# Routing of a mixture-of-experts kernel cut into finer pieces, its start-up loads moved, and a bfloat16 table of down weights made in DRAM

### What does this kernel compute?

```python
def ffn(h):                                            # h: tokens x 1024
    scores = sigmoid(h @ router_weight.T)              # 32 experts in 4 groups
    grp = top2_sum(scores + bias, by group)            # the best 2 groups stay
    topk_idx = top_k(where(group kept, scores + bias, 0), 4)
    topk_w = 2.5 * scores[topk_idx] / sum(scores[topk_idx])
    mixed = sum_k topk_w[k] * (silu(h @ gate_e.T) * (h @ up_e.T)) @ down_e.T   # I = 512
    shared = (silu(h @ sgate.T) * (h @ sup.T)) @ sdown.T                       # I = 1024
    return mixed + shared

x = x + 0.5 * ffn(layernorm(x))
x = x + causal_attention(layernorm(x))                 # one head of 128
x = x + 0.5 * ffn(layernorm(x))
```

### What does the change do?

Three things change. VectorE's routing is cut into steps that are issued ahead of the steps of the shared expert's blocks; the ranks come after block 1 instead of block 0, the one-hot tables in the fourth and fifth blocks, the slot lists after the fifth. The first load of the shared expert's weights moves from the wait for x to behind the fifteenth tile of the first layer norm, and no longer stands ahead of the constants. GpSimd copies the down weights of the 32 experts from the float32 input to a bfloat16 table in DRAM, 17 after the first shared load, 8 after the second pass's shared load, and 7 near the end of the third layer norm; in the second pass the down weights are loaded from that table.

```diff
@@ build_program
+    wcache = nc.dram_tensor("wcache", [NR * 128, 4096], BF16, kind="Internal").ap()
@@ pe_shared
-                    if a == 0 and nt in (1, 2):
-                        for t in range(8 * nt - 8 + 2 * c, 8 * nt - 6 + 2 * c):
+                    q = IC * (NNT * a + nt) + c
+                    if 12 <= q < 20:
+                        for t in range(2 * q - 24, 2 * q - 22):
                             pe_rows(te, inv, t)
...
-                if a == 0 and nt == 0:
+                if a == 0 and nt == 1:
                     pe_rank(te, inv)
@@ dve_select, dve_weigh and dve_place are cut into functions, with the same instructions
-    def dve_select(v, dv, inv):
+    def dve_select_groups(v, dv, inv):
...
+    def dve_select_best(v, dv):
...
+    def dve_select_index(v, dv):
+        v.wait_ge(dv.sem, dv.n)
...
+    def dve_select_mask(v, dv):
...
-    def dve_weigh(v, dv, inv):
+    def dve_weigh_pick(v, dv):
...
+    def dve_weigh_norm(v, dv):
...
-    def dve_place(v, dv, inv):
+    def dve_place_offsets(v, dv, inv):
...
+    def dve_place_tokens(v, dv):
...
+    def dve_place_split(v, dv):
...
+    def dve_route_step(v, dv, inv, q):
+        if q == 0:
+            dve_select_groups(v, dv, inv)
+        elif q == 1:
+            dve_select_best(v, dv)
+        elif q == 3:
+            dve_select_index(v, dv)
+        elif q == 4:
+            dve_select_mask(v, dv)
+        elif q == 5:
+            dve_weigh_pick(v, dv)
+        elif q == 6:
+            dve_weigh_norm(v, dv)
+        elif q == 8:
+            dve_place_offsets(v, dv, inv)
+        elif q == 9:
+            dve_place_tokens(v, dv)
+        elif q == 10:
+            dve_place_split(v, dv)
+        elif 12 <= q < 20:
+            for t in range(2 * q - 24, 2 * q - 22):
+                dve_onehot(v, dv, inv, t)
@@ dve_shared
                 for c in range(IC):
                     i = IC * blk_ + c
-                    if a == 0 and nt in (1, 2):
-                        for t in range(8 * nt - 8 + 2 * c, 8 * nt - 6 + 2 * c):
-                            dve_onehot(v, dv, inv, t)
+                    dve_route_step(v, dv, inv, IC * (NNT * a + nt) + c)
...
-                if a == 0 and nt == 0:
-                    dve_weigh(v, dv, inv)
-                    dve_place(v, dv, inv)
-                elif a == 0 and nt == 2:
+                if a == 1 and nt == 0:
                     dve_slots(v, dv, inv)
@@ dve_program
-            dve_select(v, dv, inv)
@@ pool_setup
         g.dma_start(out=rwT[:, :], in_=rw_in).then_inc(S["s_rw"], 16)
-        g.wait_ge(S["s_x3"], 16)
-        for a in range(2):
-            g.dma_start(out=wT_sb[2 * a][:, :], in_=wsh_in[a]).then_inc(S[f"w_sh{a}"], 16)
@@
+    def pool_convert(g, lo, hi):
+        for e in range(lo, hi):
+            g.dma_start(out=wcache[128 * e:128 * (e + 1), :],
+                        in_=wch[1][128 * e:128 * (e + 1), :]).then_inc(S["w_cv"], 16)
+
-    def pool_sp_w(g, k, bound, part):
+    def pool_sp_w(g, inv, k, bound, part):
         b = k % NL
         j = PL * b + k // NL
+        src = wcache if inv == 1 and part == 1 else wch[part]
         g.indirect_dma_start(
-            out=wL[b][:, WCOL[part][0]:WCOL[part][1]], out_offset=None, in_=wch[part],
+            out=wL[b][:, WCOL[part][0]:WCOL[part][1]], out_offset=None, in_=src,
@@ pool_sparse
+            if inv == 1 and k == 0:
+                g.wait_ge(S["w_cv"], 16 * NR)
...
             for a in range(2):
                 g.dma_start(out=wT_sb[2 * a][:, :],
                             in_=wsh_in[a]).then_inc(S[f"w_sh{a}"], 16)
+            pool_convert(g, 17, 25)
+            g.wait_ge(S["ln_x"], 3 * TT - 2)
+            pool_convert(g, 25, NR)
@@ pool_program
         pool_setup(g)
+        g.wait_ge(S["ln_x"], TT - 2)
+        for a in range(2):
+            g.dma_start(out=wT_sb[2 * a][:, :], in_=wsh_in[a]).then_inc(S[f"w_sh{a}"], 16)
+        pool_convert(g, 0, 17)
```

More of the change, by code:

```diff
@@ L38 @@
     "rt_mm", "rt_sg", "rt_sel", "rt_rk", "rt_ab", "rt_r", "rt_row",
-    "w_sh0", "w_sh1",
+    "w_sh0", "w_sh1", "w_cv",
     "sh_g", "sh_u", "sh_act", "sh_mul", "sh_d", "sh_acc",
@@ L536, in dve_select @@
         v.wait_ge(dv.sem, k)
+    def dve_select_best(v, dv):
+        sfc3 = sfc.rearrange("p (g j) -> p g j", j=8)
+        rt1_3 = rt1.rearrange("p (g j) -> p g j", j=8)
+        m1, m2, cnt, gs = (g_[:, :] for g_ in gsm)
+        v.wait_ge(dv.sem, dv.n)
         gs3 = gs.rearrange("p (t g) -> p t g", g=4)
@@ L563, in dve_select @@
             k = dv(v.max(out=mx8[:, 8 * t:8 * (t + 1)], in_=rt1[:, 32 * t:32 * (t + 1)]))
-        v.wait_ge(dv.sem, k)
+    def dve_select_index(v, dv):
+        v.wait_ge(dv.sem, dv.n)
         for t in range(TT):
@@ L1021, in pool_sparse @@
                 pool_sp_x(g, inv, XB - 1, bound)
-            pool_sp_w(g, k, bound, 0)
-            pool_sp_w(g, k, bound, 1)
+            pool_sp_w(g, inv, k, bound, 0)
+            if inv == 1 and k == 0:
+                g.wait_ge(S["w_cv"], 16 * NR)
+            pool_sp_w(g, inv, k, bound, 1)
         pool_sp_x(g, inv, XB, bound)
@@ L1030, in pool_sparse @@
                 g.wait_ge(S["sp_u"], J + 1)
-                pool_sp_w(g, m + NL, bound, 0)
+                pool_sp_w(g, inv, m + NL, bound, 0)
             if m >= 1:
@@ L1034, in pool_sparse @@
                     g.wait_ge(S["sp_d"], 2 * J)
-                    pool_sp_w(g, m - 1 + NL, bound, 1)
+                    pool_sp_w(g, inv, m - 1 + NL, bound, 1)
                 pool_sp_out(g, inv, m - 1, bound)
```

### Where does the old version spend its time?

One profiled execution on the slowest core, in us unless ns is written; L12 is line 12 of the kernel. 1 busy time (PEld: TensorE's weight loads), 2 busy tenths in 40 slices (PEclk: granted clock), 3 DMA queues, 4 the chain that ended last, 5 costly groups with the idle time before them and its releaser, 6 DMA issues.

```text
span 2714.9 us, 30485 instructions; the slowest of 8 cores (2612.6 to 2714.9 us)
## 1 busy us (share of the span) xinstructions
PE 1767.1 (65%) x9739; PEld 839.2 (31%) x9739; DVE 918.6 (34%) x1599; ACT 526.3 (19%) x846; POOL 792.3 (29%) x800
## 2 busy tenths in 40 slices
PE   0478956666888977623475689676567876877600
PEld 0233323333444433311223233333233433433300
DVE  1575311111222222158647763211112211222166
ACT  0500111111222222113235001111112211222100
POOL 2001034434555544310000010344245544554200
PEclk9989988888998988866775799888789888988855
DMA  9202389999988999977601013799998679989698
GB/s 207 73 1 49 56 150 185 199 202 191 205 173 169 192 196 198 181 217 265 152 8 55 1 35 67 160 185 200 193 183 183 129 152 169 173 161 192 166 305 295
DMA packets 128360, 425.88 MB, mean 157 GB/s; under 512 B 60609, under 2 KB 60737, under 8 KB 110034
## 3 DMA queue, kind: packets, MB, share of 16 engines
q0 software_dynamic: 102288, 331.66, 62.4%
q1 hardware_dynamic: 25922, 92.28, 10.1%
HBM read 1361.18 MB, written 117.44 MB: 545 GB/s over the span
## 4 chain that ended last, share of the span: by engine, by line
DMA 42%; PE 34%; DVE 13%; issue 6%; POOL 2%; ACT 1%; another core or an unknown queue 1%; DVEq 0%; SPq 0%; POOLq 0%; ACTq 0%
DMA wT<-wch,idxwi 31%; PE pa L341 7%; PE pa L350 7%; PE pb L325 5%; DMA wT<-pout_d 4%; DVE x_sb L798 4%; PE pb L287 4%; PE pa L271 3%; PE pa L261 3%; DMA xfm<-wch,idxwi 3%; DMA xln<-xln_d,rowi 3%; PE pb L302 2%; DMA x_sb<-x 1%; DVE bnscr L490 1%; PE pb L311 1%
## 5 line engine op out<-in xcount | busy, mean ns | idle before, releaser
L341 PE MATMUL pa<-wT,xgT 128*128 128x512 bf16 x1152 | 336.3, 445 | 367.4 <-DMA wT<-wch,idxwi 362.4
L771 DVE COPY hfm<-pb 128x512 bf16<-128x512 bf16 x192 | 81.6, 425 | 1059.0 <-PE pb L311 1055.1
L988 POOL DMA_INDIRECT xln<-xln_d,rowi x96 | 98.6, 1027 | 781.0 <-DVE rowi L722 475.0
L996 POOL DMA_INDIRECT wT<-wch,idxwi x288 | 286.4, 995 | 134.6 <-issue 53.0
L341 PEld LDWEIGHTS pa<-wT,xgT 128*128 128x128 bf16 x1152 | 120.1, 108 | 555.5 <-issue 477.0
L325 PE MATMUL pb<-wT,hfm 128*128 128x512 bf16 x1152 | 273.4, 380 | 21.7 <-DMA wT<-wch,idxwi 21.6
L350 PE MATMUL pa<-wT,xgT 128*128 128x512 bf16 x1152 | 285.7, 393 | 0.0
L912 ACT ACTIVATE sG<-pa 128x512 bf16<-128x512 f32 x192 | 114.6, 597 | 754.8 <-PE pa L341 754.8
L784 DVE TENSOR_TENSOR sG<-pa,sG 128x512 bf16<-128x512 f32 x192 | 132.8, 691 | 283.0 <-PE pa L350 281.6
L798 DVE SCALAR_TENSOR_TENSOR x_sb<-wT,w4a,x_sb 128x1024 f32<-128x1024 f32 x128 | 164.4, 1284 | 89.5 <-DMA wT<-pout_d 78.9
L902 ACT COPY xfm<-pb 128x512 f32<-128x512 f32 x192 | 112.3, 585 | 307.7 <-PE pb L325 295.0
(11 more groups left out here) (184 smaller groups left out, 2027.5 us busy)
## 6 DMA issues: line engine op xcount, KB each, us to landing
wT<-pout_d SPq DMA_DIRECT2D x32, 2048.0 KB, 10.5
wT<-wsh POOLq DMA_DIRECT2D x4, 3072.0 KB, 28.4
x_sb<-x SPq DMA_DIRECT2D x4, 2048.0 KB, 20.7
xln_d<-xln SPq DMA_DIRECT2D x32, 256.0 KB, 2.0
y<-x_sb SPq DMA_DIRECT2D x16, 512.0 KB, 11.7
wT<-wch,idxwi POOLq DMA_INDIRECT x288
xln<-xln_d,rowi POOLq DMA_INDIRECT x96, 21.8
xfm<-wch,idxwi POOLq DMA_INDIRECT x96
```

The source lines that it names most:

```text
L341: i_ = te.matmul(pGU[k % 2][:, 0:512], xT[:, 128 * kk:128 * (kk + 1)], wL[b][:, 512 * kk:512 * (kk + 1)], start=(kk == 0), stop=(kk == KC ...
L988: g.indirect_dma_start(out=xg[b], out_offset=None, in_=xln_d, in_offset=IndirectOffsetOnAxis(rowi[:, j:j + 1], 0), bounds_check=bound["tok ...
L996: g.indirect_dma_start(out=wL[b][:, WCOL[part][0]:WCOL[part][1]], out_offset=None, in_=wch[part], in_offset=IndirectOffsetOnAxis(idxwi[:, ...
```

### What were the times without the change?

| | us |
|---|---|
| median of 3 runs | 2704.4 |
| lowest and highest run | 2698.37 and 2721.18 |
| the profiled execution's own time | 2716.45 |
| span of its slowest core (core 4), the one shown | 2714.9 |
| spans of the other cores | 2612.6 to 2689.3 |

### Faster or slower?

Run time went down by 5.1%.

The changed kernel takes 2560.75 us (median of 4 runs, 2555.28 to 2588.35), the kernel before 2701.39 us beside it; the ratio is 0.9487, 95% interval 0.9402 to 0.9573. In a second measurement it was 0.9485 (0.9384 to 0.9586). So 5.1% are gained, some 139 us. In some executions the cores of one half of the chip show a lower granted clock and the time is longer; every ratio here, and the times of the experiments, are of the other executions.

What follows compares the result with a forecast made beforehand. The shared expert was taken as bound by TensorE with gaps, the second pass's routed experts as 88% DMA-busy. 2704 - 30 - 50 - 75 gave about 2550 us; likeliest 2555 us, range 2500 to 2620.

Steps and rivals of the forecast that it cites:

- the start: First pass's start: waits for constants and in the layer norm go, shared expert starts near 82 instead of 112 us; about 30 us.
- the routing: Shared expert, both passes: finer VectorE steps close about half of TensorE's gaps, 25 us in each pass, 50 us together.
- the bfloat16 table: Second pass's routed experts: down sets take 3.1 instead of 6.2 us, 105 us less DMA work, counted as 75 us.
- the copies: About 6 to 9 us each; 17 where DMA is at 20%, others beside attention and second shared expert; counted as nothing.
- a casting load costs by the float32 bytes it reads: Down-weight loads: 337 GB/s plain against 196 GB/s in the mostly casting queue; a 2.1 MB down set takes 6.2 us.
- The strongest way to slower: Table saves no DMA time and 17 copies hold back first routed loads by 100 us: 2735 us; slower had chance 0.03.

### Why was the prediction right, and which terms were off?

The prediction was 2555 us as a sum of about 30 us from the start, 50 us from the routing and 75 us from the bfloat16 table, with nothing for the copies. The measured time was 2560.75 us, ratio 0.9487. The main cause is the table. With the table made and not read, the kernel took 0.976 of the time before, so about 74 of the 139 us hang on it. With neither copies nor table, that is with the new start and the new routing alone, it took 0.975, or some 67 us less than before, where the prediction has 80.

**The table, counted at 75 us: right, and for the reason given.** The step was that a casting load costs by the float32 bytes it reads, so that half the bytes are half the DMA time; it came from two queues' rates (337 GB/s plain, 196 GB/s written where most loads cast). It forecast 105 us less DMA work, by some 34 loads, a number that no row shows; the stage's DMA engines were busy for 757 us before and 642 us after, 115 us less. A rival was that the stage is shorter because it begins at another time; with the loads from the input put back and everything else kept it took 848 us, against 860 us before and 792 us after. Another was that the table as such is better to read; with the table in float32 the stage took 857 us, beside 779 us with bfloat16 on the same chip; core for core the bfloat16 table took 60 to 80 us off it. That the 115 us became 68 to 78 us is as was reckoned: TensorE, busy for 615 us of the stage, and waits for gate and up weights (150 us left) now make a larger part of it. The two queues' rates were a rough ground, since each moves other transfers as well, and a load of bfloat16 rows differs from a casting load in two things, the bytes and the cast. Stretches with one kind of transfer are cleaner, here core 4 of the changed kernel: the load of x (plain float32), the shared loads (cast to bfloat16), the copies, the first routed loads.

```profile
10.00:22.00 12.00, 0.60 (x2) 0.49 (x2) 3.73 (x11) 1.69 (x3) 6.30 (x8) 1.00 1.01 328
60.00:100.00 40.00, 21.84 (x207) 11.62 (x208) 17.23 (x72) 8.36 (x10) 6.04 (x13) 1.00 1.02 174
100.00:260.00 160.00, 144.55 (x693) 62.16 (x692) 108.60 (x186) 14.33 (x24) 7.12 (x7) 0.98 0.99 113
260.00:280.00 20.00, 18.73 (x87) 7.98 (x84) 6.05 (x9) 2.39 (x4) 0.00 (x0) 1.00 1.03 173
```

The last column counts the bytes written. With the DMA engines full, the plain load moves 328 GB/s, and the casting load writes 174 GB/s from twice as many bytes, so it reads 348 GB/s: it costs what it reads, and the cast adds nothing that shows. No stretch holds loads of bfloat16 rows alone, so that they cost half is shown by the stage and not by a rate. The copies, which write to DRAM, cost by both ends: 113 GB/s of bfloat16 from twice as many bytes read is 339 GB/s both ways, and in the kernel with a float32 table 167 GB/s from as many read is 334 GB/s. "HBM Reference" of the Trainium skill, section "Specifications (TRN2)", gives about 358 GB/s for a core when both cores of a domain stream; the copies' 334 to 339 GB/s, all 8 cores at work, agree with a bound of that size, if reads and writes share it.

**The start, counted at 30 us: right at its place, a part given back later.** The constants came at 16.8 us instead of 47.9, the layer norm ended near 63 instead of 109 us, and the shared expert began at 79.3 us instead of 112.5: 33 us. With the load put back alone, a wait of 18.5 us in the layer norm was there again, the shared expert began at 111.1 us and the kernel took 0.9603 of the time before, 1.2% more than the changed kernel. But the first routed stage then ended only about 20 us later. So some 12 of the 32 us do not reach the end of that stage; the time alone, 31 us with intervals of some 0.5 and 0.9%, does not tell 20 from 33.

**The routing, counted at 25 us in each pass: right in the second, wrong in the first.** The shared stages did shrink, from 233 us each to 206 and 210 us, by the 50 us forecast. The step that failed is that in the first pass the finer steps close the gaps and that what they close reaches the end. With the routing issued as before and all else kept, the first shared stage took 219 us, not 233: the selection of experts then runs in the 13 us in which TensorE waits for the shared weights, which come later now. So of the two gaps of 13 us the moved load alone closes one. The sum counted that gap once, and at the end of the first shared stage it came out (55 us forecast, 60 us measured: 285.6 against 345.9 us), but half of the routing's share there does not need the finer steps. And the 14 us that they do give there were lost behind: with the routing as before the first routed stage began 14 us later and ended at 1105.5 us, as in the changed kernel (1106.7 us). In the second pass, where the DMA engines have idle time ahead of the routed stage (27% busy), the 23 us stayed.

**The copies, counted at nothing, 6 to 9 us each: too low.** The 17 copies keep the DMA engines full for about 160 us, 9.4 us each, after the shared loads; the share of busy time is 0.99 from 100 to 260 us, when the shared expert has 26 us left. The first routed loads are issued at 225 us and stand behind the copies in the queue. Without any copies the first routed stage took 807 us instead of 819, and in the mean of the eight cores it ended 7 to 17 us earlier. The strongest way to slower that the prediction named, copies that hold back the first routed loads, is thus real, at about 12 us in place of its 100. (Its 2735 us do not follow from its own terms: 2704 - 80 + 100 is 2724.) How much of the 12 us is left at the end of the kernel the times do not show: 0.975 without copies, 0.976 with copies that nobody reads. With copies that write float32 the first shared stage and the wait for the first tokens behind it took 235 to 237 us on every core, 30 us more, and with the gain of the table lost as well the kernel took 0.998 of the time before.

**One loss under three heads.** Start, routing and copies each lack some 12 us in the first pass, and this looks like the same 12 us. The copies end near 260 us whatever TensorE does. With no copies, with the start put back (shared expert done at 320 us) or with the routing put back (300 us) the first routed stage took 806 to 809 us; with the shared expert done at 286 to 290 us, close behind the copies, it took 819 to 821 us, in three profiled executions. That the copies cause all three is read from these lengths; no run takes out the copies together with the start or the routing.

There is also luck in the sum. In the traces of core 4 the changed kernel is 61 us ahead at the end of the first routed stage (1106.7 against 1168.0 us), where the forecast was 55 without a price for the copies. That stage, 821 us, was as long as before, 822 us, although it carries that price: without the copies it took 807 us, for a reason that no run isolates, and some of it may belong to the profiled execution of before, which was 15 us slower than the median.

### What carries over to other kernels?

Weights that are loaded more than once with a cast can be cast once into a DRAM table during a stage whose DMA engines are idle; the later loads then take DMA time by the smaller elements, and the copies' own time has to be compared with the idle stretch and with what stands behind them in the same queue. A gap closed on TensorE is worth its length only if the next stage does not wait for DMA work that ends at the same time regardless; look at the end of that next stage, not at the end of the one that was shortened. Where two parts of a change can each close the same gap, either alone does, so taking one of them out does not bring the gap back.

### What did the runs show of the hardware?

- A load from DRAM that casts float32 to bfloat16 cost by the float32 bytes: with the DMA engines full it wrote 174 GB/s, 348 GB/s read, beside 328 GB/s of a plain float32 load.
- A copy from DRAM to DRAM cost by what it reads and writes together: 9.4 us for 2.1 MB of float32 to 1.05 MB of bfloat16, against an estimate of 6.2 us by the read bytes alone (2.1 MB at the 337 GB/s of the plain transfers).
- A closed gap gives back a little more than its length. Before, the eight matmuls behind the 13 us gap took 3.47 us at a granted clock of 0.50, 1.2 GHz, and the next eight 1.89 us at 1.00, 2.4 GHz. Over the second shared stage the granted clock was 0.91 before and 0.97 after, and TensorE was busy for 188.0 us (869 matmuls on record) and then 185.7 us (872). The changed kernel pays this too where it still waits: behind the 12.33 us for the shared weights the first eight took 3.57 us; the granted clock on record there is 1.00, which does not fit that time and stays open. "TensorE: Matmul & The Clock Gate" of the Trainium skill, section "What's actually happening", gives two levels, 1.2 GHz after idling and 2.4 GHz when busy; the rows agree, with 0.50 behind the gap and 1.00 right after.
